# Last stage in five units, with pooled means by TensorE and a gated residual summed beforehand

## What was changed

Layer 3 now goes by five units of 4, 4, 4, 2 and 2 images, and the last down product signals after its second image as well; the second half of it goes to bank 6. The pooled mean comes from TensorE: for each image a matmul with the image as weights and one moving column of 1/128; ScalarE copies the result, and its copy of the turned images is one instruction without sums. VectorE computes V = (x1 + b2 - x) * gate + x ahead of the down product, and then new x = down * gate + V with one instruction for each image. On TensorE the gates and the response of unit 2 stand inside the last down product. Each store has its own semaphore, and SyncE no longer waits for the store before it.

```diff
+UNITS = ((0, 4), (4, 4), (8, 4), (12, 2), (14, 2))
+NUN = len(UNITS)
...
+    c[:, C_ONE] = 1.0 / S
...
@@ -348,12 +352,11 @@
             for g in range(NG):
                 keys_in(1, g)
 
-            for g in range(NG):
-                sp.wait_ge(r_o, g + 1)
-                if g >= 1:
-                    sp.wait_ge(r_out, 16 * g)
-                sp.dma_start(out[GB * g:GB * g + GB].rearrange("b s d -> s b d"), zS[:, g % 2, :, :]).then_inc(r_out, 16)
-            sp.wait_ge(r_out, 16 * NG)
+            for i, (b, n) in enumerate(UNITS):
+                sp.wait_ge(r_o, i + 1)
+                sp.dma_start(out[b:b + n].rearrange("b s d -> s b d"), zS[:, i % 2, 0:n, :]).then_inc(r_out[i], 16)
+            for i in range(NUN):
+                sp.wait_ge(r_out[i], 16)
 
 
         @block.gpsimd
@@ -758,12 +761,21 @@
 
                     n = NG * l + g + 1
                     pe.wait_ge(m_g, NF * n)
-                    if g >= 2:
+                    if l == 0 and g >= 2:
                         pe.wait_ge(m_t, n - 2)
+                    if l and g >= 2:
+                        pe.wait_ge(m_x, g - 1)
                     for j in range(GB):
+                        bank, at = 6 + g % 2, j
+                        if l and g == NG - 1 and j >= 2:
+                            bank, at = 6, j - 2
+                            if j == 2:
+                                pe.wait_ge(m_x, NG - 1)
                         for f in range(NF):
-                            ins = mm(P[:, 6 + g % 2, D * j:D * j + D], gT[:, g % 2, f, D * j:D * j + D], W2[:, l, f, :],
+                            ins = mm(P[:, bank, D * at:D * at + D], gT[:, g % 2, f, D * j:D * j + D], W2[:, l, f, :],
                                      start=(f == 0), stop=(f == NF - 1))
+                        if l and g == NG - 1 and j == 1:
+                            ins.then_inc(m_y, 1)
                         if between and j < GB - 1:
                             between(j)
                     ins.then_inc(m_y, 1)
@@ -787,9 +799,11 @@
                             if g + 1 < NG:
                                 turn(g + 1)
                         if l and g == NG - 1 and j == 0:
+                            pooled(1)
                             turn_out(1)
 
                     if l and g == NG - 1:
+                        pooled(0)
                         turn_out(0)
                     down(g - 1, between)
                     if l and g == 1:
@@ -798,24 +812,31 @@
                 def last_between(j):
                     if j == 0:
                         gate2(0)
+                        response(1)
+                        gate1(1)
                     elif j == 1:
-                        gate1(1)
-                        response(1)
+                        gate2(1)
+                        pooled(2)
+                        turn_out(2)
                     else:
-                        gate2(1)
-                        turn_out(2)
+                        gate1(2)
+                        response(2)
+                        pooled(3)
+                        turn_out(3)
+                        gate2(2)
 
                 if l:
                     gate1(0)
                     response(0)
                     down(NG - 1, last_between)
-                    gate1(2)
-                    response(2)
-                    gate2(2)
-                    turn_out(3)
                     gate1(3)
                     response(3)
+                    pooled(4)
+                    turn_out(4)
                     gate2(3)
+                    gate1(4)
+                    response(4)
+                    gate2(4)
                 else:
                     down(NG - 1, lambda j: turn_normed(1, j) if j < 2 else None)
 
@@ -841,29 +862,40 @@
                 ins.then_inc(rm_pe, 1)
 
 
-            def turn_out(g):
-
-                pe.wait_ge(m_x, g + 1)
-                pe.wait_ge(*((r_hT, g - 1) if g >= 2 else (m_hT, 2 * NG)))
-                for j in range(GB):
-                    ins = tr(P[:, g % 2, D * j:D * j + D], X[:, GB * g + j, :], ident)
+            def pooled(i):
+
+                b, n = UNITS[i]
+                pe.wait_ge(m_x, i + 1)
+                pe.wait_ge(*((r_ba, i - 1) if i >= 2 else (m_g, 2 * NF * NG)))
+                for j in range(n):
+                    ins = mm(P[:, 4 + i % 2, 24 + j:25 + j], X[:, b + j, :], CST[:, C_ONE:C_ONE + 1], start=True, stop=True)
+                ins.then_inc(r_ps, 1)
+
+            def turn_out(i):
+
+                b, n = UNITS[i]
+                pe.wait_ge(m_x, i + 1)
+                pe.wait_ge(*((r_hT, i - 1) if i >= 2 else (m_hT, 2 * NG)))
+                for j in range(n):
+                    ins = tr(P[:, i % 2, D * j:D * j + D], X[:, b + j, :], ident)
                 ins.then_inc(r_T, 1)
 
-            def gate1(g):
-                pe.wait_ge(r_hT, g + 1)
-                pe.wait_ge(*((r_ba, g - 1) if g >= 2 else (m_g, 2 * NF * NG)))
-                mm(P[0:R, 4 + g % 2, 8:8 + GB], W1T[:, :], pl[:, g % 2, 0:GB], start=True, stop=True).then_inc(r_g1, 1)
-
-            def gate2(g):
-                pe.wait_ge(r_h1, g + 1)
-                mm(P[:, 4 + g % 2, 16:16 + GB], W2G[:, :].to_broadcast([R, 128]), pl[0:R, g % 2, 4:4 + GB], start=True, stop=True).then_inc(r_g2, 1)
-
-            def response(g):
-                par = g % 2
-                pe.wait_ge(r_hT, g + 1)
+            def gate1(i):
+                n = UNITS[i][1]
+                pe.wait_ge(r_pc, i + 1)
+                mm(P[0:R, 4 + i % 2, 8:8 + n], W1T[:, :], pl[:, i % 2, 0:n], start=True, stop=True).then_inc(r_g1, 1)
+
+            def gate2(i):
+                n = UNITS[i][1]
+                pe.wait_ge(r_h1, i + 1)
+                mm(P[:, 4 + i % 2, 16:16 + n], W2G[:, :].to_broadcast([R, 128]), pl[0:R, i % 2, 4:4 + n], start=True, stop=True).then_inc(r_g2, 1)
+
+            def response(i):
+                par, n = i % 2, UNITS[i][1]
+                pe.wait_ge(r_hT, i + 1)
                 pe.wait_ge(rm_dve, 5)
-                pe.wait_ge(*((r_t, g - 1) if g >= 2 else (m_g, 2 * NF * NG)))
-                for j in range(GB):
+                pe.wait_ge(*((r_t, i - 1) if i >= 2 else (m_g, 2 * NF * NG)))
+                for j in range(n):
                     ins = mm(P[:, 2 + par, D * j:D * j + D], cT[:, par, D * j:D * j + D], RM[:, :], start=True, stop=True)
                 ins.then_inc(r_m, 1)
 
@@ -1063,41 +1095,55 @@
                 attention(l)
                 feed_forward(l)
             af(MOD[:, :], SAFE[:, :], ACT.Sigmoid).then_inc(su_act, 1)
-            def evac(g):
-
-                act.wait_ge(r_T, g + 1)
-                if g >= 2:
-                    act.wait_ge(r_m, g - 1)
-                    act.wait_ge(r_g1, g - 1)
-                for j in range(GB):
-                    ins = af(cT[:, g % 2, D * j:D * j + D], P[:, g % 2, D * j:D * j + D], ACT.Copy, accum_out=pl[:, g % 2, j:j + 1])
-                ins.then_inc(r_hT, 1)
-
-            def hidden(g):
-                act.wait_ge(r_g1, g + 1)
-                if g >= 2:
-                    act.wait_ge(r_g2, g - 1)
-                af(pl[0:R, g % 2, 4:4 + GB], P[0:R, 4 + g % 2, 8:8 + GB], ACT.Relu, bias=GB1[:, 0:1], scale=1.0 / S).then_inc(r_h1, 1)
-
-            def gate(g):
-                act.wait_ge(r_g2, g + 1)
-                if g >= 2:
-                    act.wait_ge(r_st, g - 1)
-                af(pl[:, g % 2, 8:8 + GB], P[:, 4 + g % 2, 16:16 + GB], ACT.Sigmoid, bias=GB2[:, 0:1]).then_inc(r_ba, 1)
-
-
+            def pool_copy(i):
+                act.wait_ge(r_ps, i + 1)
+                if i >= 2:
+                    act.wait_ge(r_g1, i - 1)
+                n = UNITS[i][1]
+                af(pl[:, i % 2, 0:n], P[:, 4 + i % 2, 24:24 + n], ACT.Copy).then_inc(r_pc, 1)
+
+            def evac(i):
+
+                act.wait_ge(r_T, i + 1)
+                if i >= 2:
+                    act.wait_ge(r_m, i - 1)
+                w = D * UNITS[i][1]
+                af(cT[:, i % 2, 0:w], P[:, i % 2, 0:w], ACT.Copy).then_inc(r_hT, 1)
+
+            def hidden(i):
+                act.wait_ge(r_g1, i + 1)
+                if i >= 2:
+                    act.wait_ge(r_g2, i - 1)
+                n = UNITS[i][1]
+                af(pl[0:R, i % 2, 4:4 + n], P[0:R, 4 + i % 2, 8:8 + n], ACT.Relu, bias=GB1[:, 0:1]).then_inc(r_h1, 1)
+
+            def gate(i):
+                act.wait_ge(r_g2, i + 1)
+                if i >= 2:
+                    act.wait_ge(r_st, i - 1)
+                n = UNITS[i][1]
+                af(pl[:, i % 2, 8:8 + n], P[:, 4 + i % 2, 16:16 + n], ACT.Sigmoid, bias=GB2[:, 0:1]).then_inc(r_ba, 1)
+
+            pool_copy(0)
             evac(0)
+            pool_copy(1)
             evac(1)
             hidden(0)
             gate(0)
             hidden(1)
             gate(1)
+            pool_copy(2)
             evac(2)
             hidden(2)
+            pool_copy(3)
+            evac(3)
```

(126 more changed lines are left out.)

## The computation

```python
    # layer 2, the end
    x1 = x + attn_out
    h2 = layernorm(x1, gamma2, beta2)
    ff = jax.nn.gelu(h2 @ W1 + b1, approximate=False) @ W2 + b2
    x2 = x1 + ff
    g = gate_score[:, None, None]
    return x + g * (x2 - x)
...
    # layer 3
    basis = U_o @ V_o.T
    pooled = hidden_states.mean(axis=1)
    h1 = jax.nn.relu(pooled @ gate_w1.T + gate_b1)
    base_act = jax.nn.sigmoid(h1 @ gate_w2.T + gate_b2)
    mod = jax.nn.sigmoid(safety_score[:, None] / TEMPERATURE)
    strength = (base_act * mod * knob)[:, None, :]
    proj = hidden_states @ basis
    feats = proj @ basis.T[:, :R]
    response = feats @ resp_w.T + resp_b + safety_bias
    return hidden_states + strength * response
```

## Where the time went without the edit

| | |
|---|---|
| median of 3 runs | 346.87 us (345.76 to 347.6) |
| profiled execution, its own time | 345.0 us |
| its span in the profile | 342.5 us |
| TensorE matmul busy (PE) | 305.9 us, 89% of the span |
| VectorE busy (DVE) | 237.6 us, 69% |
| ScalarE busy (ACT) | 233.4 us, 68% |
| GpSimd busy (POOL) | 185.8 us, 54% |
| chain that ended last | PE 69%, DVE 12%, POOL 9%, ACT 5%, issue 2%, DMA 2% |

### Profiler output for the unedited kernel

One profiled execution on the slowest core, in us unless ns is written; L12 is line 12 of the kernel. 1 busy time (PEld: TensorE's weight loads), 2 busy tenths in 40 slices (PEclk: granted clock), 3 DMA queues, 4 the chain that ended last, 5 costly groups with the idle time before them and its releaser, 6 DMA issues.

```text
span 342.5 us, 8964 instructions
## 1 busy us (share of the span) xinstructions
PE 305.9 (89%) x3047; PEld 216.9 (63%) x3047; DVE 237.6 (69%) x1488; ACT 233.4 (68%) x451; POOL 185.8 (54%) x235
## 2 busy tenths in 40 slices
PE   2999698899999998969999968999999987899992
PEld 1876365566667666855777545666676666667782
DVE  5498864778788785584176667888898857852274
ACT  4924548788898888427444487989989993554722
POOL 7770018898888988022000098999988950541000
PEclk9999999999999999969999999999999999899997
DMA  8368998999989500000000200000000000000012
GB/s 205 75 184 196 237 230 189 232 235 235 237 196 202 127 2 3 2 0 2 0 0 18 84 26 2 2 4 2 1 2 3 3 2 1 2 0 0 2 46 77
DMA packets 51016, 26.24 MB, mean 77 GB/s; under 512 B 5478, under 2 KB 50204, under 8 KB 50972
## 3 DMA queue, kind: packets, MB, share of 16 engines
q1 hardware_dynamic: 50156, 25.09, 33.7%
q10 hardware_dynamic: 816, 0.59, 0.6%
HBM read 20.95 MB, written 1.05 MB: 64 GB/s over the span
## 4 chain that ended last, share of the span: by engine, by line
PE 69%; DVE 12%; POOL 9%; ACT 5%; issue 2%; DMA 2%; SPq 1%; DVEq 0%
PE P L644 13%; PE P L619 8%; PE P L755 8%; PE P L765 8%; PE P L669 7%; POOL WORK L416 7%; DVE WORK L1300 4%; PE P L632 3%; PE P L732 2%; PE P L547 2%; DVE WORK L1182 2%; DVE ST L1116 2%; PE P L615 2%; PE P L654 2%; DMA V<-in_itok_B 2%
## 5 line engine op out<-in xcount | busy, mean ns | idle before, releaser
L416 POOL TENSOR_TENSOR WORK<-WORK,MX 128x1024 f32<-128x1024 f32 x64 | 120.1, 1899 | 77.7 <-DVE MX L1300 77.7
L1004 ACT ACTIVATE WORK<-P 128x1024 f32<-128x1024 f32 x64 | 65.0, 1015 | 14.9 <-PE P L644 14.9
L644 PEld LDWEIGHTS P<-CST,WORK 128*128 128x128 f32 x512 | 55.3, 141 | 29.6 <-issue 26.1
L644 PE MATMUL P<-CST,WORK 128*128 128x128 f32 x512 | 68.1, 276 | 6.6 <-ACT WORK L1004 2.7
L1300 DVE CUSTOM_DVE_ANT_0 WORK<-P,FS 128x128 f32<-128x128 f32 x256 | 56.5, 286 | 17.9 <-PE P L619 15.1
L997 ACT ACTIVATE WORK<-WORK 128x1024 f32<-128x1024 f32 x64 | 67.1, 1049 | 0.8 <-POOL WORK L416 0.8
L1300 DVE CUSTOM_DVE_ANT_0 WORK<-P,CST 128x128 f32<-128x128 f32 x256 | 56.5, 286 | 14.5 <-PE P L619 14.5
L669 PE MATMUL P<-WORK,VP 128*32 128x128 f32 x1024 | 41.4, 279 | 1.7 <-DVE gcm L1283 1.6
L1300 DVE DVE_READ_ACCUMULATOR2_ANT MX<- 128x1 f32 x512 | 42.6, 83 | 0.0
L619 PE MATMUL P<-KM,QF 32*128 32x512 f32 x256 | 36.5, 640 | 1.4 <-DVE MX L1300 1.3
L669 PEld LDWEIGHTS P<-WORK,VP 128*32 128x32 f32 x1024 | 24.1, 109 | 12.7 <-issue 12.5
(11 more groups left out here) (176 smaller groups left out, 501.0 us busy)
## 6 DMA issues: line engine op xcount, KB each, us to landing
FS<-in_fside_Bx16xSxS SPq DMA_DIRECT2D x64, 256.0 KB, 5.5
WORK<-in_x SPq DMA_DIRECT2D x4, 256.0 KB, 5.9
W<-in_L_cond_W SPq DMA_DIRECT2D x4, 256.0 KB, 3.2
KM<-WORK SPq DMA_DIRECT2D x16, 64.0 KB, 4.6
KM<-FS SPq DMA_DIRECT2D x16, 64.0 KB, 1.9
out<-WORK SPq DMA_DIRECT2D x4, 256.0 KB, 2.3
V<-MSK SPq DMA_DIRECT2D x2, 256.0 KB, 5.3
V<-MSK SPq DMA_DIRECT2D x1, 384.0 KB, 5.0
```

The source lines that it names most:

```text
L416: pool.tensor_tensor(SE[:, c, :, :], SE[:, c, :, :], MX[:, c, :, None].to_broadcast([128, HU, S]), ALU.subtract).then_inc(a_sub, 1)
L644: ins = tr(P[:, 4 + hh // 4, S * (hh % 4):S * (hh % 4) + S], SE[:, v % 4, hh, :], ident)
L1004: af(pT[:, v % 2, :, :].rearrange("p h k -> p (h k)"), P[:, 4:6, :].rearrange("p a k -> p (a k)"), ACT.Copy).then_inc(a_pT, 1)
```

## Measured

The kernel now needs 1.6% more time.

The changed kernel took 351.42 us (median of 4 runs, 349.93 to 352.95) beside 346.31 us for the kernel before; the ratio is 1.0159, 95% interval 1.0099 to 1.0219. It is slower by more than the noise, by 1.0% to 2.2%.

What follows compares the result with a forecast made beforehand. The prediction took TensorE to be the bound up to the last down product: 5.7 us later there, less 1.8 in the tail and 0.3 in the store, made 3.6 us more, taken as 3.3; forecast 350.2 us, range 347.6 to 352.2.

Steps and rivals of the forecast that it cites:

- the three terms of its tail: Behind the last down product: unit 2's store goes out after 2.1 us, lands in 2.3, bias and output take 1.2.
- TensorE is the bound up to the last down product: From 320.4 to 332.3 us waits run through TensorE almost without a gap; added work ends the down product 5.7 us later.
- 28 instructions for means ahead of the last down product's end: On TensorE, all but two of sixteen matmul pairs precede that end, at 0.11 us an instruction: 3.1 us more.
- wait for the last gelu: Ahead of the first pooled mean: it waits for the gelu ending at 321.1 us, where a turn started at 320.4: 0.8 us.
- response, gates and half turn of other units moved ahead: Ahead of the last down product: group 2's response 1.09 us, gates 0.31 and about 0.15, half a turn 0.22: 1.8 us.
- The tail: From the last down product to the last output instruction: 5.7 instead of 7.5 us, so 1.8 us saved.
- The last store: At the kernel's end: half as large, so about 0.3 us less.
- The step that missed: overlap: On TensorE, mean products might overlap better, so 3.3 us was taken instead of the sum of 3.6.

Runs made afterwards that it cites:

- the larger comparison: The changed kernel once more, unaltered, beside the kernel before, 12 runs beside 23: 350.01 beside 346.64 us, ratio 1.0081 (1.0043 to 1.0119).

## Review

### Why the prediction was right

The prediction was 350.2 us with a range of 347.6 to 352.2; measured were 351.42 us and, in the larger comparison, 350.01 us. The direction and the mechanism held, and so did the size of the large terms; two steps did not. In its working are two small slips of 0.1 us: the first turn and the end of the gelu lie 0.73 us apart in the trace, not 0.8, and the three terms of its tail, 2.1, 2.3 and 1.2 us, make 5.6 and not 5.7 us.

**Main cause.** The change puts more work, and one wait, on TensorE, whose instructions already set the time up to the end of the last down product, in order to relieve ScalarE, whose did not: the mean products and their wait take 4.0 us ahead of that end (3.13 + 0.86). With the mean products taken back to ScalarE and all else of the change left in, the kernel needed 21.4 us from the last gelu to the end instead of 25.1, the same 21.4 us as the kernel before, and took 346.92 us beside 345.86 (ratio 1.0021, 0.9979 to 1.0062). In that kernel the last down product still came 2.4 us later after the gelu than in the kernel before (13.6 instead of 11.2 us), and the rest was 2.4 us shorter (7.8 instead of 10.2 us): without the mean products the change costs as much ahead of the last down product as it saves behind it.

**TensorE is the bound up to the last down product.** The prediction read this from the chain of waits, which ran through TensorE without a gap. It is so: the last down product came 6.0 us later, where 5.7 us were forecast, and the pieces are found again in the chain (together 6.06 us).

| piece, us | forecast | measured |
|---|---|---|
| 28 instructions for means ahead of the last down product's end | 3.1 | 3.13 (1.02 + 0.79 + 0.98 + 0.34) |
| wait for the last gelu | 0.8 | 0.86 |
| response, gates and half turn of other units moved ahead | 1.8 | 1.84 (1.09 + 0.31 + 0.16 + 0.28) |
| the down products of groups 2 and 3 themselves, 7.54 instead of 7.33 | none | 0.21 |
| three whole turns, 1.50 instead of 1.48 (the first two 0.50 instead of 0.44, the third 0.50 instead of 0.60) | none | 0.02 |

**The price of a mean product.** Its result is one column for each image, but an instruction of it took 0.112 us (3.13/28), as much as a turn of 128 columns (0.44/4 = 0.11 us). As an f32 matmul is two instructions and a turn is one, the mean of an image costs 0.22 us, twice its turn. An instruction of the down product, with 128 moving columns, takes the same 0.11 us (0.89/8). What the two have in common are weights of 128 columns, and eight loads of them take the same time ahead of the means (L871) and of the down product (L775):

```profile
325.40 0.97 PEld L871 LDWEIGHTS P<-CST,X 128*128 128x128 f32 x8
335.93 0.97 PEld L775 LDWEIGHTS P<-W,WORK 128*128 128x128 f32 x8
```

The prediction priced it by instructions with weights of that width and not by its one moving column. By the Trainium skill, TensorE: Matmul & The Clock Gate, section LDWEIGHTS (loading the stationary operand), a weight load takes P/1.2 ns for P columns, which makes an estimate of 107 ns for 128. The pace in the traces agrees: 112 ns from one mean product to the next, 105 ns where sixteen follow each other (1.68/16). A single load is recorded as 192 ns long, and the records overlap.

**The wait for the gelu.** The first mean product waited for the last gelu, and it stood ahead of a turn and a down product that did not have to. The wait was 0.86 us, and it comes from the program rather than from the data: the product writes to bank 4, which the third gelu of the group is the last to read (L1088 reads banks 2 to 5 in turn), but it waits until all 32 gelus of the kernel are counted. The third gelu was done at 322.26 us, before the up product ended at 322.40 us:

```profile
321.57 0.69 ACT L1088 ACTIVATE WORK<-P,COL 128x512 f32<-128x512 f32 x1 [0.17 <-PE P L758]
322.43 0.69 ACT L1088 ACTIVATE WORK<-P,COL 128x512 f32<-128x512 f32 x1 [0.17 <-PE P L758]
```

So a wait for 31 would have cost almost nothing; this was not run. With only the first mean placed one image later, the wait vanished and the span after the gelu was 1.0 us shorter, 24.1 instead of 25.1 us.

**The tail.** Forecast were 5.7 us from the last down product to VectorE's end instead of 7.5, measured 5.5: a saving of 2.0 us where 1.8 was forecast. The prediction also named what eats part of the gain of half units: the last unit waits for the store of unit 2, which is issued 2.0 us after the down product (342.34 us). VectorE stood 1.19 us for it, and with four output buffers the span after the gelu was 1.2 us shorter, with TensorE's part unchanged. The late store is a matter of VectorE's order: the gate of unit 2 was there at 339.56 us (L1125 on ScalarE starts at 339.30 us and takes 0.26 us), and VectorE stood idle for 1.27 us until 340.39 us, because the new x of the last two images comes before unit 2's output in its program. The other order was not run. The last store landed in 1.8 us instead of 2.3, 0.3 us of which showed in the span.

**The step that missed: overlap.** The sum was 3.6 us, and 0.3 us were taken off it because mean products might overlap better. They did not, at 0.112 us each where 0.11 us was reckoned. The changed part cost 3.7 us, and the sum as it stood would have been the better number.

**The step that was missing: the clock ahead of the change.** In the first trace 2.0 us were lost by 49 us, where nothing was changed, with a granted clock of 0.50 from 41 to 47 us. The same kernel, run again, had full clock there and was 2.1 us shorter in span (346.1 us), with the changed part at 25.1 us as before. So the loss can be there or not with the same program, and it is no part of what the change must cost; of the 5.1 us between the first medians 3.7 us are the change, and the larger comparison, at 3.4 us, is nearer to that. Half clock in this place stood in four of five traces with the change and in none of two without it, but the mean granted clock over all recorded executions is the same, 0.972, with the change (16) and without (66). Whether the change makes it likelier in this place stays open.

### What to carry to other kernels

Before work is moved from one engine to another, look which of the two the chain of waits runs through: relieving ScalarE by 0.8 us cost TensorE 3.7 us of busy time (309.6 instead of 305.9 us, both at full clock near 40 us). A matmul with one moving column was not small here: with 128 columns of weights it took as long as one with 128 moving columns. When units are made smaller at the end of a kernel, count the output buffers anew, since the last unit is then ready before the store two units back has landed; and put an instruction that waits for another engine behind those that don't, and let it wait for the last reader of its own bank only.

### What the runs showed of the hardware

- A whole kernel can shift by 2.0 us by the clock alone, in the same program: the granted clock between 41 and 47 us was 0.50 in one execution of the changed kernel and 1.00 in another. Ahead of it TensorE stood idle for 2.10 or 2.11 us in all seven usable traces, so this gap alone did not tell which came. The turn behind the gap started at 39.59, 39.61 and 39.84 us in the three traces that kept full clock, and at 38.41, 38.93, 39.06 and 39.09 us in the four that lost it; why is not shown.
- A store of half the size does not land in half the time: 128 KB took 1.8 us, 256 KB took 2.3 us. By the Trainium skill, DMA: Bandwidth & Descriptors, section Anatomy of one DMA — SWDGE (gpsimd) path, a DMA on the path of GpSimd costs about 2.0 us fixed plus its bytes over 436 GB/s. These stores were issued by SyncE, so the figure need not hold for them; the trace agrees that most of the time is fixed, but with less of it, an estimate of 1.3 us if a line is drawn through the two sizes (1.8 - (2.3 - 1.8)).
- ScalarE's copy with a sum took 0.16 us for an image and its accumulator read 0.09 us by the starts in the trace; four of them took 1.14 us (331.43 to 332.57 us in the kernel before), and one copy of all four without sums 0.60 us.
